# A graph layer with batch norm: another place for slot values and one-hots, and another order of the second stage's first loads

### Which function is being tuned?

```python
summed = segment_sum(x[src], dst)
aggr = summed / maximum(cnt, 1)[:, None]
h = aggr @ W_l.T + b_l + x @ W_r.T
mu, var = mean(h, axis=0), mean(square(h - mu), axis=0)
y = x + relu((h - mu) * rsqrt(var + EPS) * gamma + beta)
out = layernorm(y, axis=-1)
```

### What does the change do?

vals, valsx, hot and hotx move to adjoining places, under set 5 of hx. Set 5 is loaded in turn U - 3, when the last slots are filled. Sets 0 and 1 (x alone; their h is the last two groups' read-back) and set 2 are asked for in turn U - 2, when the last gathers have landed; before, sets 0 and 1 did not wait for the gathers, and set 2 stood a turn later. After the column sums (s_b0) come sets 3, 4, 6 and 7 where 3 to 6 came, and so set 7 no longer waits for s_done.

```diff
-        vals = s1("vals", [P, WIN, U, 6], BF16)
-        valsx = s1("valsx", [P, WIN, U, 4], BF16)
         ct = s1("ct", [P, 4, 24], F32)
...
         x_sum = s1("x_sum", [P, KC], F32)
+        vals = s1("vals", [P, WIN, U, 6], BF16)
+        valsx = s1("valsx", [P, WIN, U, 4], BF16)
...
         zero.close()
 
+        hot = s1("hot", [P, HOTS, P], BF16)
+        hotx = s1("hotx", [P, WIN, P], BF16)
...
-        hot = sr("hot", [P, HOTS, P], BF16)
-        hotx = sr("hotx", [P, WIN, P], BF16)
         right.close()
...
-        THERE, EARLY2, KEPT = 2, 3, 7
+        THERE, EARLY2, SLOTS2, KEPT = 2, 3, 5, 8
...
-            def load2(first, end):
+            def load2(first, end, but=None):
                 for k in range(first, end):
-                    load2_h(k)
-                    load2_x(k)
+                    if k != but:
+                        load2_h(k)
+                        load2_x(k)
...
                             after_group(g, g % 2)
+                    if u == U - REACH:
+
+                        sp.wait_ge(s_slot, U)
+                        load2(SLOTS2, SLOTS2 + 1)
                     if u == U - 2:
 
                         sp.wait_ge(s_dm, TG * G + 1)
-                        load2(0, THERE)
-                    if sums_at(u + 1) is not None:
-                        load_sums(sums_at(u + 1))
-                    if u == U - 1:
-
                         sp.wait_ge(s_ge, 16 * U)
                         for h in range(2):
                             sp.wait_ge(s_gn[h], 16 * U)
                             sp.wait_ge(s_gf[h], 16 * U)
-                        load2(THERE, EARLY2)
+                        load2(0, EARLY2)
+                    if sums_at(u + 1) is not None:
+                        load_sums(sums_at(u + 1))
                 sp.wait_ge(s_b0, 1)
-                load2(EARLY2, KEPT)
+                load2(EARLY2, KEPT, SLOTS2)
```

### What did one profiled run look like?

One profiled execution on the slowest core, in us unless ns is written; L12 is line 12 of the kernel. 1 busy time (PEld: TensorE's weight loads), 2 busy tenths in 40 slices (PEclk: granted clock), 3 DMA queues, 4 the chain that ended last, 5 costly groups with the idle time before them and its releaser, 6 DMA issues.

```text
span 2485.2 us, 30617 instructions
## 1 busy us (share of the span) xinstructions
PE 1733.4 (70%) x9738; PEld 1433.4 (58%) x9738; DVE 1739.0 (70%) x3316; ACT 1500.9 (60%) x3164; POOL 1404.8 (57%) x688
## 2 busy tenths in 40 slices
PE   7999999999999999999999999999300000000000
PEld 6788888888888888888888888887100000000000
DVE  7845776776676677677777677666577777666666
ACT  4343555555555555555555545554499998887877
POOL 5034556655664655555665565566495565665654
PEclk9999999999999999999999999999755555555555
DMA  6466888888887888888888888888999999999998
GB/s 200 146 225 202 271 272 266 258 256 279 270 277 252 268 263 269 258 275 271 255 269 274 272 254 269 262 268 246 374 425 427 426 426 426 426 422 410 420 416 342
DMA packets 125540, 750.87 MB, mean 302 GB/s; under 512 B 20809, under 2 KB 20809, under 8 KB 65982
## 3 DMA queue, kind: packets, MB, share of 16 engines
q1 hardware_dynamic: 71710, 616.35, 66.0%
q0 software_dynamic: 53664, 132.51, 20.5%
HBM read 512.70 MB, written 246.74 MB: 306 GB/s over the span
## 4 chain that ended last, share of the span: by engine, by line
PE 55%; DMA 21%; ACT 9%; DVE 7%; POOL 4%; issue 4%; SPq 0%; POOLq 0%; DVEq 0%; ACTq 0%
PE pd L605 11%; PE pd L606 11%; PE pd L607 11%; DMA out<-hx 9%; DMA hx<-h_scratch 6%; ACT hx L992 4%; ACT hx L982 3%; PE p L711 3%; PE pz L711 2%; PE pz L712 2%; PE pz L713 2%; PE p L712 2%; PE p L713 2%; POOL hx L1530 2%; DMA xf<-x,gi 2%
## 5 line engine op out<-in xcount | busy, mean ns | idle before, releaser
L605 PE MATMUL pd<-wc_hi,x_hi 128*128 128x512 f32 x1564 | 612.7, 392 | 18.4 <-DVE wc_lo L1032 15.3
L606 PE MATMUL pd<-wc_lo,x_hi 128*128 128x512 f32 x1564 | 611.1, 391 | 0.0
L607 PE MATMUL pd<-wc_hi,x_lo 128*128 128x512 f32 x1564 | 610.4, 390 | 0.0
L839 ACT ACTIVATE h_out<-pd 128x512 f32<-128x512 f32 x391 | 233.5, 597 | 581.3 <-PE pd L607 581.2
L1503 POOL DMA_INDIRECT h_scratch<-zz,si x156 | 305.5, 1958 | 404.3 <-ACT zz L886 196.1
L1530 POOL TENSOR_TENSOR hx<-hx,scale_b 128x2560 f32<-128x2560 f32 (+1 forms) x72 | 338.0, 4707 | 192.2 <-DMA hx<-h_scratch 192.2
L605 PEld LDWEIGHTS pd<-wc_hi,x_hi 128*128 128x128 f32 x1564 | 294.8, 188 | 80.2 <-issue 16.5
L607 PEld LDWEIGHTS pd<-wc_hi,x_lo 128*128 128x128 f32 x1564 | 294.4, 188 | 62.3
L606 PEld LDWEIGHTS pd<-wc_lo,x_hi 128*128 128x128 f32 x1564 | 294.7, 188 | 57.8
L1452 POOL DMA_INDIRECT xf<-x,gi x156 | 276.8, 1775 | 47.6 <-issue 46.6
L1012 DVE TENSOR_TENSOR x_lo<-raw,x_hi 128x640 fp32r<-128x640 f32 x300 | 227.3, 812 | 87.6 <-ACT x_hi L831 87.6
(11 more groups left out here) (265 smaller groups left out, 3538.6 us busy)
## 6 DMA issues: line engine op xcount, KB each, us to landing
raw<-xT_whole SPq DMA_DIRECT2D x78, 1280.0 KB, 8.0
h_scratch<-h_out SPq DMA_DIRECT2D x78, 1280.0 KB, 11.6
hx<-x SPq DMA_DIRECT2D x78, 1280.0 KB, 20.8
hs<-h_scratch SPq DMA_DIRECT2D x76, 1280.0 KB, 6.2
hx<-h_scratch SPq DMA_DIRECT2D x59, 1280.0 KB, 15.4
out<-hx SPq DMA_DIRECT2D x59, 1280.0 KB, 18.1
h_out<-h_scratch SPq DMA_DIRECT2D x18, 1280.0 KB, 15.4
out<-h_out SPq DMA_DIRECT2D x18, 1280.0 KB, 18.1
```

The source lines that it names most:

```text
L605: pe.matmul(pd[i][0:n, :], hi, wc["hi"][:, kc, :], start=kc == 0, stop=False)
L606: pe.matmul(pd[i][0:n, :], hi, wc["lo"][:, kc, :], start=False, stop=False)
L607: last = pe.matmul(pd[i][0:n, :], lo, wc["hi"][:, kc, :], start=False, stop=kc == KC - 1)
L839: act.activation(h_out[0:n, b, t, :], pd[(b + t) % 2][0:n, :], ACT.Copy).then_inc(s_ev, 1)
```

### How long did it take before?

| what | value |
|---|---|
| time, median of 3 runs | 2484.82 us (2480.74 to 2485.38) |
| the profiled execution: time, span | 2486.98 us, 2485.2 us |
| busy share of PE, DVE, ACT, POOL | 70%, 70%, 60%, 57% |
| moved by DMA | 750.87 MB, mean 302 GB/s |
| loads of hx: KB each, median us to landing | 1280.0, 15.4 (from h_scratch) and 20.8 (from x) |

### What was expected?

The prediction took the DMA engines to bound the second stage, so filling earlier idle time with one set's loads would take 6.7 us off 2484.8 us, giving about 2478 us, between 2470 and 2486.

### Did it help?

Change in run time: +0.16%.

The changed kernel takes 2488.82 us (median of 20 runs, 2484.62 to 2492.43), the kernel before 2484.85 us in the same session (20 runs). The ratio is 1.0016, 95% interval 1.0009 to 1.0023: slower by about 4 us. 2478 us, between 2470 and 2486, was forecast. The profiled execution of the changed kernel has a span of 2486.6 us.

The account below looks back on a forecast made before the run.

Parts of the forecast that it names:

- The second stage is bounded by the DMA engines: Output stage, from about 1760 us: DMA share 1.01, so a load gains only by moving into earlier idle time.
- 6.65 us of idle time before the second stage: Last turns of the first stage: four 5 us stretches idle for 6.65 us, to take one 2.62 MB set, 6.3 us.
- The last neighbour gather lands sooner: End of the first stage: the early set replaces two x loads beside the 9.28 us gather; no further gain counted.
- Loads 0 to 2 have more time before the last scatter: End of the first stage: 5.2 MB of loads share the engines with earlier scatters; no further gain counted.
- The strongest way to the other side: Loads 0 to 2 delay last read-backs and scatters by 10 us; second stage starts late, about 2490 us; slower had 0.14.

### Why was the prediction wrong?

The main cause of the slowdown: the change puts 5.2 MB of second-stage loads, where 2.6 MB stood, beside the last scatters and read-backs of the first stage, and these set the column sums, the first output store and with it the end. From the landing of the last gather to the first store the changed kernel needs 72.1 us, the kernel before 64.2 us. With this order of loads alone, set 5 left in its old place in time, the kernel took 2486.56 us, ratio 1.0014 (1.0004 to 1.0023); with set 5 early and the old order, 2482.87 us, ratio 0.9998 (0.9989 to 1.0008). Taking the loads from beside the scatters turned the loss into a gain: with only set 2 moved behind the last read-back (and set 5 early) 2477.84 us, ratio 0.9970 (0.9959 to 0.9982); with sets 0 to 2 behind it 2480.26 us, ratio 0.9980 (0.9970 to 0.9989).

Point by point:

- **The second stage is bounded by the DMA engines, so a load moved into earlier idle time is worth its bytes.** This step failed. It took a DMA share of 1.01 as a bound on the whole stage. In the kernel before, the chain of waits runs almost only through ScalarE from 1800 us, soon after the first store, to 1982 us, and only then through stores and loads, though the share is 1.01 all along. At the start of the stage 9 sets of buffers can be filled ahead; then loads must wait for stores. The first store comes at a moment that the column sums set, and in the profiled executions of both kernels and of six variants the span ended 688.3 to 692.4 us after it, whether or not the DMA engines had run dry around it. The second store leaves 11.1 us after the first (1795.64 and 1806.74 in the changed kernel), which is the likely room in which left-over loads cost nothing; this was not tried by itself. The plainest proof: with the first loads of one set, 2.62 MB, not made at all, the kernel before took 2483.74 us, ratio 1.0006 (0.9997 to 1.0015), where 6.3 us were to be saved by the prediction's rate of 417 GB/s.
- **6.65 us of idle time before the second stage get filled.** Nearly right, and worth nothing: the DMA shares of the four stretches of 5 us that were counted, between 1715 and 1760 us, rose from 0.72, 0.55, 0.67 and 0.73 to 1.00, 1.06, 0.82 and 1.01. Against that the changed kernel has 9.6 us of new idle time between 1775 and 1810 us, where there was none.
- **The last neighbour gather lands sooner, since the set loaded early takes the place of two x loads beside it.** Right: 6.8 us in place of 9.28. With set 5 in its old place in time, and so no such load beside it at all, it took 3.1 us. The last gather landed at 1723.59 instead of 1728.56 us, and the way from there to the first store lost more than that.
- **Loads 0 to 2 have more time before the last scatter; no further gain or loss is counted for the order.** This failed too. That the wait for the gathers holds these loads back puts all 5.2 MB into the stretch in which the scatters of the last two turns and two read-backs of sums must get through. The second scatter of the turn before the last took 13.8 us in place of 8.1, and the read-back of sums behind it 12.7 in place of 5.6. The first scatter of the last turn took 12.6 us with 5.2 MB there, 10.7 with the 2.6 MB of the kernel before, 7.8 with none (set 2 behind the last read-back).
- **The strongest way to the other side: loads 0 to 2 stand ahead of the last read-backs, about 2490 us.** The way was right in kind and near in time (2488.82 us). The measured 0.16% lies within 0.2%, which had a chance of 0.28; "faster" had 0.58. In the changed kernel one read-back took 12.71 us and its squares started at 1753.08 instead of 1744.90 us. But the place in the queue alone does not decide: with the read-backs asked for ahead of these loads the squares started at 1746.11 us, and the time stayed at 2486.99 us (ratio 1.0015), because then the last scatter took 13.82 us and the last read-back 9.11.

The scatters are issued by GpSimd and the loads by SyncE, and the scatters that stand beside loads still take longer in these traces. The Trainium skill, in "DMA: Bandwidth & Descriptors", section "Issuing engines are not separate DMA queues", states that DMAs of all issuing engines run on the same 16 DMA engines and interleave there; by that rule a scatter has to share with loads beside it, and the 7.8 us of the first scatter of the last turn with no such loads against 12.6 us beside 5.2 MB agree.

What stays open: the change also lets set 7 be loaded a little sooner, which wasn't run by itself (in the kernel with set 5 early and the old order, which has it, the time was that of the kernel before). Nor was it tried whether moving set 2 without the early set 5 gives the same 7.4 us; since the early set alone gave nothing, the move is the likely source, but the two may need each other: with set 2 moved, the DMA share stayed at 1.00 to 1.02 from 1755 to 1830 us, so bytes may have begun to count again. And with sets 0 to 2 moved, no second-stage load stands beside the last scatters, but the very last one still took 10.7 us; what holds it is open.

### What carries over to other kernels?

A stage that is full at 1.01 of the DMA engines can still have a start that is not bound by them: look where its first store is released, and whether the loads ahead of it already fill all buffers before that; then, as here, another early load is worth nothing, and an earlier first store is worth its time. Follow the chain of waits there, not the DMA share. Idle DMA time in front of such a point can be the room that a chain of small dependent transfers needs; bulk loads put there were paid for here in the chain's latency. Ask for prefetches behind the last transfer of the chain, not beside it, and measure what a load is worth by leaving it out once.

### What did the runs show of the hardware?

- A scatter with accumulation (128 rows of 2 KB, the first of the last turn) took 5.8 and 7.8 us from issue to landing with no second-stage loads asked for beside it, 10.6 to 10.8 us beside 2.6 MB and 12.1 to 15.2 us beside 5.2 MB. It is not always short without them: the next scatter took 10.7 us in the kernel with loads 0 to 2 behind the last read-back.
- A gather of neighbours' rows (the last one) took 3.1 us with no second-stage load asked for ahead of it, 4.3, 6.8 and 7.0 us with the two loads of set 5 ahead of it, and 9.28 us with two loads of x asked for at the same time.
- With no second-stage loads beside the scatters, the DMA engines were still full there at little throughput: a share of 1.01 moved only 154 GB/s, between 1725 and 1730 us of the kernel with loads 0 to 2 behind the last read-back, against 417 to 426 GB/s at the same share over long stretches of the second stage of the kernel before. A DMA share of 1 does not mean that the bytes move at full rate.
